# The next layer's first group beside the last MLP projection

### What does this kernel compute?

```python
# layer 2, end
y = layer_norm(hidden, ln2_w, ln2_b)
y = jax.nn.gelu(y @ fc_w + fc_b, approximate=True)
y = y @ proj_w + proj_b
x = hidden + y
# layer 3, start
xa = _ln(x, ln1_w, ln1_b)
sx = jnp.concatenate([state[:, 1:2] - xa[:, :1], xa[:, :-1] - xa[:, 1:]], axis=1)
xxx = jnp.tanh((xa + sx * maa_x) @ maa_w1).reshape(b, l, 5, DM)
xxx = jnp.einsum('blfd,fde->blfe', xxx, maa_w2)
xm = xa[:, :, None] + sx[:, :, None] * (maa_stack + xxx)
xk, xw, xv, xr, xg = (xm[:, :, j] for j in range(5))
```

### Which lines change?

Layer 2 gets a tail. For the last pair of groups, the MLP itself does the first group's projection and addition; the second group's is done in the tail, inside the first `front` of layer 3: a quarter of it after the mean's matmuls ("out 6"), three quarters after the variance's ("means 2"), and its addition on VectorE after the token shift ("scale 2"). Layer 3's early weights wait for the additions of the last output projection rather than for the attention, and six of its nine pieces now count as early rather than three. To free the space that the first `front` writes and that those weights need, layer 2's bias vectors lie behind the recurrent layers' memory, with a transfer of their own, and the MLP's weights lie just below its activations.

```diff
@@ rwkv memory
+        core.vec_at = r.at
@@ mha_attention
     Wo = r.take(C, D)
-    vec = r.take(26, C)
     w_end = r.at
     qT = r.take(C, T)
+    q_end = r.at
+    vec = Region(core.arena, core.vec_at).take(26, C)
...
-    r2 = Region(core.arena, over)
+    r2 = Region(core.arena, core.lead_at - 2 * C * F)
+    assert over <= r2.at
     fc = r2.take(C, F)
     pj = r2.take(F // P, D)
...
     def sync(sp):
-        core.load_weights(sp, after, spans(start, left, 2) + spans(left, w_end, 2),
+        sp.wait_ge(*after.early)
+        sp.dma_start(vec.rearrange("p a c -> p (a c)"),
+                     dram[name + "_w"][:, w_end - start:w_end - start + 26 * C]).then_inc(weights.sem, 16)
+        core.load_weights(sp, after, spans(start, left, 2) + [(left, w_end)],
...
@@ tensor, mlp
-            for u in range(2):
+            for u in range(2 if ahead else 1):
                 pe.wait_ge(hidden_ready.sem, hidden_ready.at(t, 16 * (u + 1)))
...
         mlp(pairs - 1, False, False, False)
+        pe.wait_ge(hidden_ready.sem, hidden_ready.at(pairs - 1, 32))
@@ vector, mlp
-            for u in range(2):
+            for u in range(2 if ahead else 1):
...
-                x = xo(t, u)
-                dve.wait_ge(proj_sum.sem, proj_sum.at(t, u + 1))
-                for c in range(C):
-                    dve.scalar_tensor_tensor(x[:, c, :], part(u, c), vec_("proj_b", c), x[:, c, :],
-                                             ALU.add, ALU.add).then_inc(mlp_added.sem, 1)
+                dve_mlp_added(dve, xo(t, u), t, u)
@@ mha_attention, end
+    def dve_mlp_added(dve, x, t, u):
+
+        dve.wait_ge(proj_sum.sem, proj_sum.at(t, u + 1))
+        for c in range(C):
+            dve.scalar_tensor_tensor(x[:, c, :], part(u, c), vec_("proj_b", c), x[:, c, :],
+                                     ALU.add, ALU.add).then_inc(mlp_added.sem, 1)
+
+    def pe_tail(pe, k):
+
+        last = lambda m: project(pe, core, 1, pj, lambda k: hid[1][:, k, :], k_chunks=F // P, m_chunks=m)
+        if k == "out 6":
+            last(range(0, 1))
+        if k == "means 2":
+            last(range(1, C)).then_inc(proj_sum.sem, 1)
+        if k == "bank 2 read":
+            pe.wait_ge(mlp_added.sem, mlp_added.at(pairs))
+
+    def dve_tail(dve, k):
+
+        if k == "scale 2":
+            dve_mlp_added(dve, group(1, pairs - 1), pairs - 1, 1)
+
+    def act_tail(act, k):
+
+        return
...
     return Layer(sync, tensor, vector, scalar, gpsimd, (mlp_added.sem, mlp_added.at(pairs)),
-                 (attention_ready.sem, attention_ready.at(TURNS)), left,
-                 (pairs, lambda t: (mlp_added.sem, mlp_added.at(t, 8))), None, (pe_lead, dve_lead, act_lead))
+                 (residual_added.sem, residual_added.at(pairs)), q_end,
+                 (pairs, lambda t: (mlp_added.sem, mlp_added.at(t, 8))), (pe_tail, dve_tail, act_tail), (pe_lead, dve_lead, act_lead))
```

More of the change, by code:

```diff
@@ L85, in __init__ @@
         self.own = r.at
-        self.lead_at = 0
+        self.lead_at = self.vec_at = 0
         self.psum = ctx.enter_context(nc.psum_tensor("psum", [P, 8, 512], F32))
@@ L1758, in mha_attention @@
     norms = [FoldedNorm(core, told, u, 0, 2 * u, 2 * u + 1).memory(r3).signals(folds) for u in range(2)]
-    r2 = Region(core.arena, over)
+    r2 = Region(core.arena, core.lead_at - 2 * C * F)
+    assert over <= r2.at
     fc = r2.take(C, F)
     pj = r2.take(F // P, D)
-    assert r2.at <= core.lead_at
     hid = [r3.take(F // P, N) for _ in range(2)]
```

### What did one profiled run look like?

The page is one execution under the profiler, slowest core; times in us unless marked ns, Lnnn a source line. Parts: engine busy times, 40 slices in busy tenths (PEclk is TensorE's granted clock), DMA queues, the critical chain, the costliest instruction groups (busy, mean ns, idle before and its releaser), DMA issues.

```text
span 3033.0 us, 53535 instructions
## 1 busy us (share of the span) xinstructions
PE 2794.6 (92%) x18016; PEld 2174.6 (72%) x18016; DVE 2018.6 (67%) x4921; ACT 1338.9 (44%) x3438; POOL 666.1 (22%) x436
## 2 busy tenths in 40 slices
PE   7999999978999999689999999999997889999986
PEld 7555555766888888585455545899996768888866
DVE  2878787678999999654555555410101799999992
ACT  1888888543444443343444444323211234444432
POOL 0011110034444444200000000000000444444440
PEclk9999999988999999899999999999997889999998
DMA  2101010323333333200000000300002333333340
GB/s 108 37 24 35 23 35 13 132 77 94 90 92 87 93 87 94 89 28 20 21 29 20 20 20 10 153 1 1 0 1 90 107 92 91 91 89 90 93 126 11
DMA packets 96168, 182.86 MB, mean 60 GB/s; under 512 B 10122, under 2 KB 87498, under 8 KB 92462
## 3 DMA queue, kind: packets, MB, share of 16 engines
q1 hardware_dynamic: 96046, 181.27, 19.3%
HBM read 171.34 MB, written 9.90 MB: 60 GB/s over the span
## 4 chain that ended last, share of the span: by engine, by line
PE 66%; DVE 13%; issue 10%; ACT 8%; POOL 1%; DMA 1%; DVEq 0%; SPq 0%; ACTq 0%; POOLq 0%
PE psum L529 20%; PE psum L318 10%; PE psum L2000 6%; PE psum L1887 4%; PE psum L1362 3%; DVE psum L739 3%; PE psum L520 3%; ACT arena L1647 3%; ACT arena L2255 2%; PE psum L1900 2%; PE psum L1942 2%; PE psum L536 2%; PE psum L1374 2%; DVE arena L754 2%; PE psum L1341 2%
## 5 line engine op out<-in xcount | busy, mean ns | idle before, releaser
L529 PE MATMUL psum<-arena 128*128 128x200 f32 x4096 | 777.9, 349 | 52.3 <-DVE arena L920 18.6
L529 PEld LDWEIGHTS psum<-arena 128*128 128x128 f32 x4096 | 727.6, 199 | 136.5 <-issue 79.6
L1163 POOL TENSOR_TENSOR arena<-arena 128x800 f32<-128x800 f32 x256 | 454.7, 1779 | 456.6 <-DVE psum L739 456.6
L754 DVE TENSOR_TENSOR_SCAN arena<-arena,psum 128x808 f32<-128x808 f32 x256 | 470.0, 1836 | 40.1 <-PE psum L520 24.9
L318 PE MATMUL psum<-arena 128*128 128x200 f32 (+1 forms) x1920 | 332.8, 335 | 15.1 <-POOLq L140 13.4
L318 PEld LDWEIGHTS psum<-arena 128*128 128x128 f32 x1920 | 328.6, 192 | 17.5 <-POOLq L140 13.4
L1647 ACT ACTIVATE arena<-arena 100x361 f32<-100x361 f32 x512 | 300.5, 590 | 86.7 <-DVE arena L1574 85.0
L1143 POOL TENSOR_TENSOR arena<-arena 128x800 f32<-128x800 f32 x80 | 141.7, 1771 | 773.9 <-DVE arena L762 526.9
L1574 DVE CUSTOM_DVE_ANT_0 arena<-psum,arena 100x361 f32<-100x361 f32 x512 | 254.2, 530 | 45.5 <-ACT arena L1647 37.9
L739 DVE TENSOR_TENSOR psum<-arena 128x808 f32<-128x808 f32 x256 | 280.0, 1094 | 5.6
L1362 PEld LDWEIGHTS psum<-arena 100*128 100x128 f32 x1536 | 145.9, 141 | 131.3 <-ACT arena L1659 60.3
(11 more groups left out here) (143 smaller groups left out, 3853.0 us busy)
## 6 DMA issues: line engine op xcount, KB each, us to landing
arena<-v_rows SPq DMA_DIRECT2D x512, 202.0 KB, 3.2
arena<-ctxT SPq DMA_DIRECT2D x32, 722.0 KB, 4.2
arena<-L_w SPq DMA_DIRECT2D x9, 1024.0 KB, 10.5
arena<-L_w SPq DMA_DIRECT2D x8, 1152.0 KB, 16.1
v_rows<-arena SPq DMA_DIRECT2D x32, 202.0 KB, 2.0
arena<-L_fc SPq DMA_DIRECT2D x4, 1024.0 KB, 7.8
arena<-L_pj SPq DMA_DIRECT2D x4, 1024.0 KB, 15.7
arena<-xT SPq DMA_DIRECT2D x4, 800.0 KB, 12.2
```

The costliest lines, as they stand in the source:

```text
L529: mm = pe.matmul(chunk(bank, j), m.W[n][:, k, c * P:(c + 1) * P], src[:, k, :], start=k == 0, stop=k == C - 1)
L754: dve.tensor_tensor_scan(m.ring[n % 4].rearrange("p j e -> p (j e)"), m.we[:, cc].rearrange("p j e -> p (j e)"), m.kv, 0.0, ALU.mult, ALU. ...
L1163: pool.tensor_tensor(sv, sv, rb, ALU.mult).then_inc(sem("r_states"), 1)
```

### What were the times without the change?

| | |
|---|---|
| time, median of 3 runs | 3028.55 us (3027.71 to 3029.18) |
| profiled execution | 3034.8 us, span 3033.0 us |
| TensorE matmul busy | 2794.6 us, 92% of the span |
| VectorE busy | 2018.6 us, 67% |
| ScalarE busy | 1338.9 us, 44% |
| GpSimd busy | 666.1 us, 22% |
| chain that ended last, by engine | PE 66%, DVE 13%, issue 10%, ACT 8%, POOL 1%, DMA 1% |

### What was predicted before the run?

The prediction took one chain across a seam between two layers to bound the kernel where the change acts. From 3028.55 us it took 21.9 for the earlier mixing matmul and 4.6 for the clock: 3002 us, range 2996 to 3010.

### Did it help?

Run time went down by 0.66%.

The changed kernel took 3006.9 us (median of four runs, 3000.84 to 3012.94) against 3028.13 us (four runs, 3027.67 to 3029.18); the ratio is 0.9934, 95% interval 0.9918 to 0.995. It is faster by 0.7 to 0.8%; the two intervals together reach from 0.5 to 0.94%.

The account below looks back on a forecast made before the run.

Parts of the forecast that it names:

- The order of the seam and its first term: Between layers 2 and 3: mean, quarter projection, variance, three quarters run end to end; first mixing matmul starts 21.9 us earlier.
- The term of the clock: After the first mixing matmul: TensorE, never idle for long, mostly at full clock; worth up to 6 us, counted 4.6.
- The sum at the seam: Across the two layers' seam: 21.9 us before the first mixing matmul plus 4.6 us of clock, 26.5 us together.
- The way to the other side: Before layer 3's norm: weights landing only at 2313.6 stall TensorE, mixing starts 8.5 us later, 3037 us; chance of slower 0.03.

### Why the prediction held, and where its sizes were off

**The main cause.** The change is faster because TensorE has the second group's projection to do while layer 3's first norm passes between VectorE and ScalarE, and because it no longer waits for weights between the two layers. From the first matmul of the last projection to the first write of the recurrence the kernel took 94.2 us before and takes 68.5 us now. With the weights requested early but the projection left ahead of the norm, this stretch was 84.0 us and the kernel took 3015.9 us, against 3026.86 before and 3001.22 with the whole change, all on one chip. So the early weights bring 10.1 us of the seam and the filled norm 15.5. Moving the memory alone, which makes room for both, left the stretch at 94.0 us. The gain of the early weights lies wholly ahead of the first mixing matmul, the first one behind the norm: from it to the recurrence's first write the kernel took 26.1 us before and 26.2 with early weights alone. Of the filled norm's 15.5 us, 12.0 lie ahead of that matmul and 3.5 behind it, where the clock is higher.

**The order of the seam and its first term: held.** The prediction laid the norm's mean, a quarter of the second group's projection, the variance and the other three quarters end to end and had the first mixing matmul start 21.9 us earlier. Measured from the projection's start, it came 68.05 us after it before and 45.85 us now: 22.2 us earlier. The norm ended 8.4 us before TensorE was free, so TensorE's own work sets this length, as forecast.

**The term of the clock: right in kind, too large.** The prediction counted 4.6 us, without a sum behind it, for a higher clock after the first mixing matmul, and expected most of that stretch at full clock. From that matmul to the recurrence's first write the kernel took 26.1 us before and takes 22.7 now, so the term is 3.4 us. The first mixing matmuls did run at full clock (1.52 us against 3.03), but over the 11.4 us from there the granted clock was only 0.76: TensorE was busy for 9.10 of them, and the second mixing step, behind a wait of 1.52 us, still took 3.03 us, as before. The prediction put such a slow step down to the idle stretch of the norm. The chain of the kernel before already spoke against that (start us, length us, what; L543 is the mixing step):

```profile
2335.31 1.63 PE psum L543 x8
2336.97 1.44 DVE arena L762 x4
```

The first step ran at full clock there too, and the second, which followed this wait for VectorE and took 3.03 us, at half. So the filled norm could not be counted on to speed it up. What was missed is that a chain of short matmuls and waits can lose the clock although no long idle stretch stands ahead of it. It need not: with six of the nine weight pieces requested late, the same step behind the same wait of 1.52 us took 1.74 us. The sum at the seam was forecast as 26.5 us and is 25.7.

**The way to the other side: its mechanism is real, its condition was not met.** The prediction's danger was that weights which land late stall TensorE with the projection undone. When six of the nine pieces were requested only after the last pair's first group, TensorE stood for 8.8 us, the seam grew from 68.5 to 78.4 us and the kernel took 3014.16 us. In the change they are requested at 2011.76 us, some 260 us before TensorE asks for them. Even the late request stayed 12.7 us ahead of the kernel before.

**The time.** 3002 us was forecast, 26.5 us less than before; the first comparison gave 3006.9 us, 21.2 less, and the second 3001.22, 25.6 less. That the second comes within 0.8 us of the forecast is partly luck: the kernel before was 1.7 us faster there than the time that the forecast started from, which more than covers the excess of the clock term. The forecast of one number did not allow for what a run brings along: with the change in it the kernel's single runs lay between 2999.16 and 3012.94 us, and the two traced ones have the same seam to 0.1 us.

### What carries over to other kernels?

Where a layer ends in independent matmuls and the next begins with a norm that goes to and fro between the engines, keep back as many of the matmuls as the norm lasts, and issue them between its steps. (Here the kept-back work lasted longer than needed, as the norm ended 8.4 us early; keeping back less was not tried.) It needs an input of the next layer that doesn't depend on the kept-back work, space that its first writes don't share with what that work still reads, and weights that have landed, since a late weight delays the kept-back work too. To judge such a change, measure the stretch itself in the trace: two profiled runs can differ elsewhere by a good part of what the change brings, here by 8.8 us ahead of a stretch that gained 25.7.

### What did the hardware show?

TensorE's granted clock differs from run to run for the same instructions. Between 500 and 800 us TensorE's instructions are the same in all six traces, apart from line numbers. Up to 500 us the mean clock was 0.99 in all of them. Between 500 and 800 us it was 0.90 and 0.91 in two and 0.94 in four, and the first two reached the last MLP projection at 2261 us, the others at 2252 to 2253. At 548 us, for example, the same 24 matmuls took 4.20 us in one trace of the changed kernel and 2.20 us in another. The two that were late are one of the kernel before and one of the changed kernel, so the change isn't the cause. The Trainium skill's page "TensorE: Matmul & The Clock Gate", section "What's actually happening", says that the gate's observation runs freely and doesn't start anew with a kernel, so that the same kernel meets the gate at another phase in each run. The traces agree as far as they go (0.90 to 0.94 for the same instructions), but no run here shows the phase itself.

The clock can outlast a short idle time, and a wait as short can also be followed by half speed. In the kernel with early weights and no tail, the mean's matmuls came 1.5 us after the projection's end and took 1.64 us, full speed; in the kernel before they came 8.9 us after it and took 3.00 us. But in the changed kernel a mixing step behind a wait of 1.52 us took 3.03 us, where the one before it, behind 0.78 us, had taken 1.62. So the length of the last wait alone doesn't tell the clock, and these runs leave open what does. The section "What's actually happening" of the Trainium skill's page "TensorE: Matmul & The Clock Gate" names 1.2 GHz as the state of an idle engine and 2.4 GHz as that of a busy one. The trace agrees: 3.00 and 1.64 us stand at 1.8 to one.
